# Another order of turns and projections within a period of the attention layers

## What was changed

On TensorE, the turns of the weights of tile t go from ahead of the turns of k to behind all of q, k and V. The first projection of V goes ahead of the first hidden product, the second one ahead of the turns of q in periods with hidden products; in the others it stays behind them. ScalarE's copies and the list that gives each turn its bank follow the same order. GpSimd refines the norms and scales k ahead of the MLP's normalisation, and scales q behind it. No operation is added or removed.

```diff
             if job(t, 5) is not None:
                 turns.append(("out", job(t, 5)))
-            if is_tile(t):
-                turns += [("pt", t, 0), ("pt", t, 1)]
             if is_tile(t + 1):
                 turns += [("qk", t + 1, 0), ("qk", t + 1, 1)]
...
                 turns += [("gate", job(t, 4), 1), ("val", job(t, 4), 1), ("gate", job(t, 4), 2), ("val", job(t, 4), 2)]
+            if is_tile(t):
+                turns += [("pt", t, 0), ("pt", t, 1)]
             if job(t, 2) is not None:
                 turns.append(("mean", job(t, 2)))
...
                 for t in range(FIRST_PERIOD, PERIODS):
+                    if is_tile(t + 1):
+                        refine(t + 1)
+                        scale(t + 1, 0)
                     if job(t, 4) is not None:
                         layer_norm(job(t, 4))
                     if is_tile(t + 1):
-                        refine(t + 1)
-                        scale(t + 1, 0)
                         scale(t + 1, 1)
...
                     if is_tile(t - 1):
                         weigh(t - 1)
+                    if is_tile(t + 1):
+                        turn_qk(t + 1, 0)
+                        turn_qk(t + 1, 1)
+                        project_v(t + 1, 0)
+                    if job(t, 4) is not None:
+                        hidden(job(t, 4), 0)
+                        if is_tile(t + 1):
+                            project_v(t + 1, 1)
+                            turn_qk(t + 1, 2)
+                            turn_qk(t + 1, 3)
+                        hidden(job(t, 4), 1)
+                        hidden(job(t, 4), 2)
+                    elif is_tile(t + 1):
+                        turn_qk(t + 1, 2)
+                        turn_qk(t + 1, 3)
+                        project_v(t + 1, 1)
                     if is_tile(t):
                         weights_across(t, 0)
                         weights_across(t, 1)
-                    if is_tile(t + 1):
-                        turn_qk(t + 1, 0)
-                        turn_qk(t + 1, 1)
-                    if job(t, 4) is not None:
-                        hidden(job(t, 4), 0)
-                    if is_tile(t + 1):
-                        project_v(t + 1, 0)
-                        turn_qk(t + 1, 2)
-                        turn_qk(t + 1, 3)
-                    if job(t, 4) is not None:
-                        hidden(job(t, 4), 1)
-                    if is_tile(t + 1):
-                        project_v(t + 1, 1)
-                    if job(t, 4) is not None:
-                        hidden(job(t, 4), 2)
...
-                    if is_tile(t):
-                        copy_weights(t, 0)
-                        copy_weights(t, 1)
                     if job(t, 4) is not None:
                         affine(job(t, 4))
                     if is_tile(t + 1):
                         copy_qk(t + 1, 0)
                         copy_qk(t + 1, 1)
+                        copy_v(t + 1, 0)
                     if job(t, 4) is not None:
                         gelu(job(t, 4), 0)
-                    if is_tile(t + 1):
-                        copy_v(t + 1, 0)
+                        if is_tile(t + 1):
+                            copy_v(t + 1, 1)
+                            copy_qk(t + 1, 2)
+                            copy_qk(t + 1, 3)
+                        gelu(job(t, 4), 1)
+                        gelu(job(t, 4), 2)
+                    elif is_tile(t + 1):
                         copy_qk(t + 1, 2)
                         copy_qk(t + 1, 3)
+                        copy_v(t + 1, 1)
+                    if is_tile(t):
+                        copy_weights(t, 0)
+                        copy_weights(t, 1)
                     if job(t, 4) is not None:
-                        gelu(job(t, 4), 1)
-                    if is_tile(t + 1):
-                        copy_v(t + 1, 1)
-                    if job(t, 4) is not None:
-                        gelu(job(t, 4), 2)
                         nc.scalar.preload_act_table_set("natural_log_exp_and_others")
```

## The program it belongs to

```python
for i in range(DEPTH):                       # 6
    x = attn_layer(shift_tokens(x), Wqkv[i], q_scale[i], k_scale[i], Wo[i]) + x
    x = ffn_layer(shift_tokens(x), ln_g[i], ln_b[i], W1[i], b1[i], W2[i], b2[i]) + x

def attn_layer(x, Wqkv, qs, ksc, Wo):
    q, k, v = jnp.split(x @ Wqkv, 3, -1)     # to heads
    q = l2norm(q) * qs
    k = l2norm(k) * ksc
    q = q * cos * scale + rotate_half(q) * sin * scale
    k = k * cos * inv + rotate_half(k) * sin * inv
    return local_attention(q, k, v) @ Wo

def ffn_layer(x, g, bln, W1, b1, W2, b2):
    xn = (x - mu) / jnp.sqrt(var + 1e-05) * g + bln
    a, gate = jnp.split(xn @ W1 + b1, 2, -1)
    return a * jax.nn.gelu(gate, approximate=False) @ W2 + b2
```

## Baseline

| | before |
|---|---|
| median time, us | 4459.14 |
| profiled execution: own time, us | 4453.36 |
| its span, us | 4451.3 |
| mean granted TensorE clock | 0.958 |
| TensorE busy over the span | 3982.7 us (89%) |
| VectorE | 3161.9 us (71%) |
| ScalarE | 2691.3 us (60%) |
| GpSimd | 2434.7 us (55%) |
| TensorE busy between 2000 and 3000 us | 945.87 us |
| granted clock there | 1.00 |

### Profiler output for the unedited kernel

The page is one execution under the profiler, slowest core; times in us unless marked ns, Lnnn a source line. Parts: engine busy times, 40 slices in busy tenths (PEclk is TensorE's granted clock), DMA queues, the critical chain, the costliest instruction groups (busy, mean ns, idle before and its releaser), DMA issues. The chain is left out here.

```text
span 4451.3 us, 161745 instructions
## 1 busy us (share of the span) xinstructions
PE 3982.7 (89%) x69962; PEld 2703.1 (61%) x70154; DVE 3161.9 (71%) x4790; ACT 2691.3 (60%) x4870; POOL 2434.7 (55%) x2168
## 2 busy tenths in 40 slices
PE   7789999999999999999999999999999994588887
PEld 5567666666766676666667666766666662122223
DVE  5577777777777777777777777777777765477755
ACT  5456666666666666666666666666666653266655
POOL 3476566666666666666666666666665651211105
PEclk9899999999999999999999999999999997599978
DMA  1123222232223322223222232322222220211100
GB/s 45 35 72 82 65 64 65 70 90 67 68 61 77 79 74 65 64 70 84 70 67 69 66 87 62 76 60 73 68 66 65 66 70 29 36 30 25 27 9 24
DMA packets 163974, 271.58 MB, mean 61 GB/s; under 512 B 40260, under 2 KB 49476, under 8 KB 162244
## 3 DMA queue, kind: packets, MB, share of 16 engines
q1 hardware_dynamic: 163272, 261.26, 23.8%
HBM read 23.84 MB, written 4.19 MB: 6 GB/s over the span
## 5 line engine op out<-in xcount | busy, mean ns | idle before, releaser
L1390 POOL TENSOR_TENSOR tr_qm<-tr_qm,tr_qn 128x1024 f32<-128x1024 f32 x384 | 910.6, 2378 | 377.8 <-DVE tr_qn L1677 375.8
L1800 ACT ACTIVATE tr_sqr<-ps 128x512 f32<-128x512 f32 x768 | 458.1, 597 | 603.2 <-PE ps L1455 570.5
L1384 POOL TENSOR_TENSOR tr_qm<-tr_qm,tr_rn 128x1024 f32<-128x1024 f32 x384 | 723.4, 1906 | 15.1
L1455 PE MATMUL ps<-tr_whi,tr_xhi 128*128 128x512 f32 x1152 | 559.9, 486 | 27.6 <-POOL tr_xlo L1399 14.6
L1674 DVE TENSOR_TENSOR tr_qm<-ps,tr_rope 128x512 f32<-128x512 f32 x768 | 524.3, 683 | 40.0 <-ACT tr_sqr L1800 33.7
L1677 DVE TENSOR_TENSOR tr_qn<-ps,tr_rope 128x512 f32<-128x512 f32 x768 | 522.0, 680 | 0.0
L1558 PE MATMUL ps<-ident,tr_qm 128*128 128x128 f32 x3072 | 432.5, 281 | 56.1 <-ACT tr_pt L1826 47.9
L1694 DVE TENSOR_REDUCE tr_nmx<-ps 128x8 f32<-128x512 f32 x384 | 247.4, 686 | 325.7 <-PE ps L1497 325.7
L1826 ACT ACTIVATE tr_pt<-ps 128x512 f32<-128x512 f32 x384 | 209.4, 595 | 428.8 <-PE ps L1525 428.8
L1685 DVE TENSOR_REDUCE tr_ss<-tr_sqr 128x16 f32<-128x1024 f32 x384 | 463.6, 1207 | 0.0
L1455 PE MATMUL ps<-tr_wlo,tr_xhi 128*128 128x512 f32 x1152 | 459.6, 399 | 0.3 <-issue 0.3
(11 more groups left out here) (242 smaller groups left out, 8162.2 us busy)
## 6 DMA issues: line engine op xcount, KB each, us to landing
tr_v<-tr_tv SPq DMA_DIRECT2D x1152, 128.0 KB
tr_v<-tr_tv SPq DMA_DIRECT2D x672, 64.0 KB
tr_wraw<-in_tr_wqkv SPq DMA_DIRECT2D x6, 1536.0 KB
tr_xs<-xa SPq DMA_DIRECT2D x48, 128.0 KB, 2.5
tr_xf<-xa SPq DMA_DIRECT2D x48, 128.0 KB, 2.3
tr_xs<-xa SPq DMA_DIRECT2D x48, 127.8 KB, 3.0
tr_xf<-xa SPq DMA_DIRECT2D x48, 127.8 KB, 2.3
sm_qs<-sm_hi SPq DMA_DIRECT2D x64, 64.0 KB
```

The costliest lines, as they stand in the source:

```text
L1384: nc.gpsimd.tensor_tensor(x, x, rn[:, n % 2, i, :].unsqueeze(2).broadcast_to([128, HEADS, DH]), ALU.mult).then_inc(scaled, 1)
L1390: nc.gpsimd.tensor_tensor(x, x, qn[:, 2 * i:2 * i + 2, :], ALU.add).then_inc(add_done, 1)
L1455: last = nc.tensor.matmul(out, x[:, par, tokens], wt[:, col:col + CH], start=(k == 0), stop=(k == 2))
L1800: nc.scalar.activation(sqr[:, i, :], PK[i % 2], ACT.Square).then_inc(sq_done, 1)
```

## Expected

TensorE was taken to set the pace in the layers. New waits of 1.85 us against 1.62 removed, 0.2 us in each of 48 groups of four periods, gave some 10 us slower: 4466 us, range 4425 to 4510.

## On the chip

Change in run time: +0.43%.

The changed kernel takes 4469.89 us (median of 20 runs, 4459.84 to 4481.76) against 4449.66 us before (20 runs, 4434.04 to 4467.27): ratio 1.0043, interval 1.0033 to 1.0054. That is 20.2 us between the medians, 0.43% slower. The 4459.14 us given above for the kernel before was the median of the first three of these runs.

The account below looks back on a forecast made before the run.

Parts of the forecast that it names:

- no change with a lean to slower: Whole kernel: some 10 us slower, counted as no change; chances: faster 0.24, within 0.5% 0.42, slower 0.34.
- The waits removed: TensorE, per group of four periods: four waits of 0.25 us (k turns) and one of 0.62 (hidden products) go, 1.62 us.
- The waits that replace them: TensorE's two shared banks, per group of four periods: new waits of 1.05, 0.6 and 0.2 us, together 1.85 us.
- the product straight behind the weights: Mean, variance or output product, in three periods of four: waits 0.35 us for the weights' copy, 1.05 us a group.
- second pair of weights: Period with hidden products: waits 0.6 us for the last gated product's bank, which VectorE reaches only after the weights' sum.
- the hidden product straight behind q: TensorE, period with hidden products: a new wait of 0.2 us.
- The strongest way to slower: First projection of V, moved up to where rotation 2 just ended: 0.3 us each period, 58 us, about 4520 us.
- GpSimd's order: GpSimd, k ahead of the normalisation: costs nothing, because the normalisation has slack.

## Looking back

### Why the prediction was right

The forecast was no change with a lean to slower, 4466 us in a range of 4425 to 4510; the time is 4469.89 us, 20.2 us above before, just inside 0.5%. The main cause is that the waits the order took away came back elsewhere, a little longer: four periods with every step at its median take 70.33 us against 70.07, some 12.5 us over 48 groups of four. Beside it, and about as large, TensorE's instructions arrive later in the score behind hidden products, where the stalls (steps over their median by more than 0.25 us) rose from 7.8 to 26.3 us; with falls elsewhere the stalls cost some 12 us net in these two traces, a rough figure, since three traces with the same order on TensorE differ by 11.8 us in all their stalls. The first part was in the forecast, the second was not. That 4466 lies so near to the time is in part luck: it was counted from 4459.14 us, the median of three runs, and over twenty the kernel before takes 4449.66; the step itself was forecast as 7 to 10 us and measured as 20.2.

- **The waits removed.** Four of 0.25 us and one of 0.62 us in each group of four periods were expected to go, and both rows went from the trace of the changed kernel: k no longer waits for the copy of the weights, and the first hidden product no longer waits for the copy of k.
- **The waits that replace them.** The forecast put 1.85 us against the 1.62 removed, 0.2 us a group and 10 us in all. Measured is 0.26 us a group. Most of it lies where it was forecast: in the three periods without hidden products 0.30 us were expected to be lost, by a wait of 0.35 us in place of 0.25 for the product straight behind the weights. That product waits 0.30 us, its step is 0.09 to 0.11 us longer than before, and the three periods together take 0.23 us more (-0.06, 0.15 and 0.14). The period with hidden products was expected to be 0.07 us shorter and is 0.03 us longer, with parts less exact than their sum. Its second pair of weights waits 0.33 us, not 0.6: the gating it waits for (VectorE's product of value and gelu) does stand behind the sum of the weights on VectorE, as forecast, but that sum ended at 2059.05, the product to be gated at 2059.07, and the gating ends 0.84 us behind its product instead of 0.79. The 0.2 us for the hidden product straight behind q has no row among the waits. In their place come the last two pairs of hidden products back to back, 3.80 us instead of 3.32 with a projection between them, and the turn of q that waits 0.27 us for the first gelu.
- **Undoing it in parts.** With V alone moved the kernel took 4459.45 us, 1.0009 of before: the 0.87 us won at k in each hidden period were spent again within that period, 0.62 of them on the last hidden products. With the weights last in the other three periods too, 4460.04 us, 1.0017. With the weights last in the hidden periods as well, which is the whole change, 1.0043. The last step adds most on the chip, but the intervals are wide (0.9995 to 1.0023 and 1.0003 to 1.0032 for the first two), and in the median periods the middle step adds more, 0.27 us a group against 0.10.
- **What the forecast left out: instructions that come late.** In the score of tile 21 TensorE stopped for 1.94 us after 112 matmuls, where it had stopped for 0.17 us before, and the packet of instructions ahead of it started 0.43 us behind the period's first matmul instead of 0.48 us ahead of it. With 64 extra turns ahead of the layers these stops left their tiles and appeared in others, so they belong to places in the instruction stream. Moving V alone raised them from 7.8 to 21.2 us, the weights at the end of the hidden period to 26.3; in the score two periods later they fell, from 24.9 to 19.5 us. When the packet starts goes with the last wait ahead of the score: VectorE's reading that ends this wait lies 1.67 us ahead of the score before, 1.20 us with V alone moved and 0.76 us with the weights last, and in each of the six traces the packet starts, in the median, some 1.2 us behind it. That is read from the traces; no run moved this wait alone. The Trainium skill, "Runtime: NRT & Kernel Launch", section "Instruction fetch mechanics", says that an engine's instructions are refilled in blocks of 16 KiB, 256 instructions, by a queue of its own, and that the cost is mostly hidden. The trace agrees with the size (558 packets, 9.14 MB, 16.4 KB each; half a block of padding moved the stops by half a block). It agrees that most packets cost nothing (499 of them in the layers, with 79 stalls of all kinds), but not that this can be left out here: 15 of 46 of these scores lost 1.3 to 2.2 us each.
- **The strongest way to slower didn't come.** The first projection of V was feared to wait for the rotation that frees its bank, 58 us in all. TensorE's waits for the rotations are 4.8 us after the change and 7.3 before.
- **GpSimd's order is neutral.** With its old order put back the time was 4475.97 us, 1.0047 of before, as slow as the whole change.

### What to carry to other kernels

When TensorE is busy nearly all the time and two banks alternate, as here, moving a turn moves its wait: count for each pair of neighbours in the new order what lies between them, and expect a gain only where some pair that had nothing between gets a long product and no other pair loses its own. Look also at the last wait ahead of the stretch that is densest in instructions, and at when it ends: here the packet of instructions for that stretch started, in the median, some 1.2 us behind that end, and as it came nearer to the stretch, by 0.47 and again by 0.44 us, the stops in it rose from 7.8 to 21.2 and 26.3 us. A long "issue" in the waits that splits a uniform run at the same count in two kernels points there, and a few padding instructions show it.

### What was not expected of the hardware

- In this unrolled kernel TensorE stops for up to 2 us where a packet of instructions comes late; in the scores behind hidden products work resumes 2.2 to 3.2 us after the packet's start (packets took 0.9 to 1.7 us). In the kernel before these and other stalls make up 79.5 us of the layers, more than the wait for the copy of the weights (43.3 us between 500 and 3600 us).
- The places shift by 8 matmuls every 8 periods, so that the stops come in bursts, every eighth tile, and not in each period. A median period doesn't show them at all; only the sum over the layers does.
- Two pairs of fp32 hidden products back to back take 3.80 to 3.94 us, against 3.32 us for the same two with a projection of V between them that is counted apart. Some 0.3 us of that is only counted otherwise, since the first matmul of a projection takes 0.79 us straight behind hidden products and 0.48 us elsewhere. What is left falls mostly at the first product of the second pair: it starts 0.60 us after the matmul before it, where the others follow at 0.43 us, and 0.14 us after ScalarE's gelu has read the bank.
